# The sort's first counting pass and prefix sum moved into the first projection steps of a graph-attention kernel

## The chip, the cores and the metric

The kernel runs on one core of one Trainium2 chip. The metric is the device time of one execution in microseconds; the time before is the median of three runs. Engines: TensorE (PE; PEld is its weight load), VectorE (DVE), ScalarE (ACT), GpSimd (POOL) and SyncE (SP), which issues most DMAs; GpSimd issues the indirect ones.

## What is computed

50000 nodes of 256 features, 12500 edges. With q from the rows x[src] and k, v from x[dst], both with the edge features, the reference takes softmax over the edges of each src node, sums, and closes with node-wise layers:

```python
Q  = concat([h_n[src], h_e], -1) @ Wq_w + Wq_b
KV = concat([h_n[dst], h_e], -1) @ Wkv_w + Wkv_b        # K, V of 4 heads x 64
scores = sum(Q * K, -1) / sqrt(64)
attn = softmax of scores over the edges with the same src
out = segment_sum(attn * V, src) @ Wo_w + Wo_b
h = layernorm(h_n + out); h = layernorm(h + ffn(h)); x = layernorm(x + h)
```

## The kernel before, in words

Three stages with a barrier behind each: project_stage computes, for every edge, V (256), four scores and the key (src) as one row and scatters the rows into edge_rows in the order of src; attend_stage does softmax and sums over neighbouring rows; node_stage runs all nodes through the output layers. Only project_stage is touched.

**Its sort.** The edges stand as 98 columns (T) of 128. A key is split into a high digit (128 values) and a low one (LOWS = 391). one_hot(i) on VectorE makes two bf16 tiles for a column, one_low (128x391, line 626) and one_high (128x128, line 627), in a ring of eight; count(i) on TensorE (line 443) adds their product to p_seen, the histogram in PSUM. The first pass counts all 98 columns, 0 to T-1. Then comes the prefix sum: a scan of p_seen on VectorE (line 645), a product with tri on TensorE (line 468), four small VectorE instructions, and line 470, which puts the start places back into p_seen by a product with ident. The second pass is the search: find(t) (lines 454, 455, 443) picks each edge's place out of p_seen by seen_hi (ScalarE, line 545) and seen_lo (VectorE, line 678), and adds column t to p_seen again; take (line 688) reads the places into pos, prepare(t) (lines 667, 671, one_hot) makes the next column ready, places(g) casts the places of a group to integers (line 554). A find waits for the take of the one ahead, and seen_high for the count of the one ahead.

**Its projection.** 25 groups (NGE) of four columns (J); the last has two. A loop step g of TensorE has four blocks of twelve 128x512 matmuls (project, lines 411 to 413: q and k, two halves each), 48 of 128x256 for V (values, lines 425 to 427), 16 tiny ones for the scores (line 435), six turns of group g+1 (line 399, transposes of the gathered rows into p_t, two buffers), and four finds. Each turn is followed by in_hi on ScalarE (line 522, high) and in_lo on VectorE (line 633, low). GpSimd gathers the x rows of group s+2 (line 344, eight indirect DMAs) and scatters the rows of group s-1 (line 356, four), and subtracts weights (weight_low, line 363). There are three row buffers (KEEP).

**Its order.** All engines run their own list in order, written out by hand, with semaphores. In the lead-in VectorE makes 98 one-hot pairs with six lows of group 0 between them, then the prefix sum; the loop follows. GpSimd: gather(0), weight_low(0), weight_low(1), gather(1). SyncE loads digit rows (high_bc, key_bc, lines 268, 270) two steps ahead and the node stage's weights in steps 1 and 4 (W_AT).

Of the kernel before, what the change touches and what calls it, by code (L numbers as in the profile page):

```python
# [13 lines left out]
P = 128  # L14
# [10 lines left out]
T = 98  # L25
# [14 lines left out]
KEEP = 3  # L40
# [15 lines left out]
def columns_of(g):  # L56

    return min(J, T - g * J)

# [35 lines left out]
def project_stage(nc, x, src, dst, edge_attr, wq, bq, wkv, bkv, wo, w1, w2, columns, broadcasts,  # L95
                  node_wts, wo_sb, ident, key_row, high_row, place_of_node, edge_rows):

    with ExitStack() as ctx:
# [24 lines left out]
        key_i = sb("key_i", [P, P], I32)  # L123
        dst_i = sb("dst_i", [P, P], I32)
        key_f = sb("key_f", [P, P])
        dst_f = sb("dst_f", [P, P])
        high_i = sb("high_i", [P, P], I32)
        high_f = sb("high_f", [P, P])
        rest_f = sb("rest_f", [P, P])
        less_f = sb("less_f", [P, P])  # L130
        low_f = sb("low_f", [P, P])
# [32 lines left out]
        q_sb = sb("q_sb", [P, KD, GE])  # L164
        qk = sb("qk", [P, KD, GE])
        row = sb("row", [P, KEEP, J, ROW])
# [54 lines left out]
        W_AT = (1, 4)  # L221
# [26 lines left out]
        def _(sp):  # L248
# [50 lines left out]
            for s in range(NGE):  # L299
                if s == 0:  # L300
                    sp.wait_ge(s_place, 1)
                    sp.dma_start(place_of_node.rearrange("(p n) -> p n", n=LOWS), place_i[:]).then_inc(s_put, 16)
                if s in W_AT:
# [4 lines left out]
                if s + 2 < NGE:  # L308
                    attr(s + 2)
                    digit_rows(s + 2)  # L310
# [6 lines left out]
        def _(pool):  # L317
            pool.memset(key_i[:], PAD_KEY).then_inc(s_pad, 1)
            pool.memset(dst_i[:], 0).then_inc(s_pad, 1)
# [57 lines left out]

        @block.tensor
        def _(pe):
            pe.wait_ge(s_const, 5)  # L380
            pe.wait_ge(s_dig, 8)
            for i, tile in enumerate((key_f, dst_f, high_f, low_f)):
                mm = pe.transpose(p_t[0][:, i * P:(i + 1) * P], tile[:], ident[:])
            mm.then_inc(s_dturn, 1)
# [31 lines left out]
            def values(g, i):  # L416

                u = g % 2
                if g >= 1:
                    pe.wait_ge(e_vo, vo_count(g - 1) - 1 + i)  # L420
                for j in range(2 * i, min(2 * i + 2, columns_of(g))):
                    acc = p_v[i][:, (j % 2) * D:(j % 2 + 1) * D]
                    for n, (k, c) in enumerate(((2, 4), (3, 5), (0, 2), (1, 3))):
                        hi, lo = in_hi[:, u, c, j * P:(j + 1) * P], in_lo[:, u, c, j * P:(j + 1) * P]
                        pe.matmul(acc, hi, wkv_hi[:, k, D:2 * D], start=(n == 0), stop=False)
                        pe.matmul(acc, hi, wkv_lo[:, k, D:2 * D], start=False, stop=False)
                        mm = pe.matmul(acc, lo, wkv_hi[:, k, D:2 * D], start=False, stop=(n == 3))
                mm.then_inc(e_v, 1)
# [30 lines left out]
            def find_k(s, k):  # L459
                if 0 <= s < NGE and k < columns_of(s):  # L460
                    find(s * J + k)
# [5 lines left out]
            pe.wait_ge(s_base, 1)  # L467
            pe.matmul(p_at[:, 0:1], tri[:], upto[:, LOWS - 1:LOWS], start=True, stop=True).then_inc(s_bef, 1)
            pe.wait_ge(s_base, 4)
            pe.matmul(p_seen[:, 0:LOWS], ident[:], zeros[:], start=True, stop=True,  # L470
                      skip_group_check=True).then_inc(s_hist, 1)
# [3 lines left out]
            for g in range(NGE):  # L475
# [3 lines left out]
                else:  # L479
                    pe.wait_ge(e_so, g)  # L480
                project(g, p_q, wq_hi, wq_lo, 0, qparts, e_q)
                if nxt:
                    turn(g + 1, 0)
                find_k(g, 0)
# [3 lines left out]
                if nxt:  # L488
                    turn(g + 1, 1)
                pe.wait_ge(e_qs, 2 * g + 1)  # L490
# [3 lines left out]
                find_k(g, 1)  # L494
                pe.wait_ge(e_qk, 2 * g + 1)
                project(g, p_k, wkv_hi, wkv_lo, P, kparts, e_k)
                if nxt:
                    turn(g + 1, 3)
                values(g, 0)
                if nxt:  # L500
                    turn(g + 1, 4)
                scores(g)
                find_k(g, 2)
                if columns_of(g) > 2:
                    values(g, 1)
                if nxt:
                    turn(g + 1, 5)
                find_k(g, 3)

        @block.scalar  # L510
        def _(act):
# [12 lines left out]
            def q_out(g, m):  # L524
                n = columns_of(g) * P
                act.wait_ge(e_q, 2 * g + m + 1)
                if g >= 1:
                    act.wait_ge(e_qk, 2 * g - 1 + m)
                act.activation(q_sb[:, m, 0:n], p_q[:, 0:n], ACT.Identity, bias=bq_c[:, m:m + 1]).then_inc(e_qs, 1)
# [17 lines left out]
            def seen_k(s, k):  # L547
                if s < NGE and k < columns_of(s):
                    seen_high(s * J + k)

# [6 lines left out]
            for i in range(NC):  # L557
                high(0, i)
            for g in range(NGE):
                nxt = g + 1 < NGE  # L560
                seen_k(g, 0)
# [3 lines left out]
                if g >= 1:  # L565
                    places(g - 1)
                seen_k(g, 1)
                if nxt:
                    high(g + 1, 1)
                q_out(g, 1)  # L570
                if nxt:
                    high(g + 1, 2)
                seen_k(g, 2)
                if nxt:
                    high(g + 1, 3)
                    high(g + 1, 4)
                scores_out(g)
                seen_k(g, 3)
                if nxt:
                    high(g + 1, 5)  # L580
                if g - 1 in W_AT:
# [3 lines left out]
            places(NGE - 1)  # L585

        @block.vector
        def _(dve):
# [5 lines left out]
            dve.tensor_copy(key_f[:], key_i[:]).then_inc(s_dig, 1)  # L594
            dve.tensor_copy(dst_f[:], dst_i[:]).then_inc(s_dig, 1)
            dve.wait_ge(s_dig, 2)
            dve.tensor_scalar(high_i[:], key_f[:], 0.5, 1.0 / LOWS, ALU.add, ALU.mult).then_inc(s_dig, 1)
            dve.wait_ge(s_dig, 3)
            dve.tensor_copy(high_f[:], high_i[:]).then_inc(s_dig, 1)
            dve.wait_ge(s_dig, 4)  # L600
            dve.scalar_tensor_tensor(out=rest_f[:], in0=high_f[:], scalar=-float(LOWS), in1=key_f[:],
                                     op0=ALU.mult, op1=ALU.add).then_inc(s_dig, 1)
            dve.wait_ge(s_dig, 5)
            dve.tensor_scalar(less_f[:], rest_f[:], 0.0, None, ALU.is_lt).then_inc(s_dig, 1)
            dve.wait_ge(s_dig, 6)
            dve.tensor_tensor(high_f[:], high_f[:], less_f[:], ALU.subtract).then_inc(s_dig, 1)
            dve.scalar_tensor_tensor(out=low_f[:], in0=less_f[:], scalar=float(LOWS), in1=rest_f[:],
                                     op0=ALU.mult, op1=ALU.add).then_inc(s_dig, 1)
            dve.wait_ge(s_dig, 8)
            dve.tensor_copy(high_b[:], high_f[:]).then_inc(s_dig, 1)  # L610

            dve.wait_ge(s_dturn, 1)
            dve.tensor_copy(key_c[:], p_t[0][:, 0:T]).then_inc(s_col, 1)
            dve.tensor_scalar(src_at[:], p_t[0][:, 0:T], float(N_NODES - 1), None, ALU.min).then_inc(s_col, 1)
            dve.tensor_copy(dst_at[:], p_t[0][:, P:P + T]).then_inc(s_col, 1)
# [881 lines left out]
```

## Time and profile before

| | us |
|---|---|
| median of three runs | 3301.99 (3301.61 to 3303.94) |
| profiled execution | 3299.99 |
| its span, first to last instruction | 3298.3 |
| project_stage in it, to the barrier's end | about 642.6 |

Over the whole span the page gives TensorE 95% busy, VectorE 78%, ScalarE 54%, GpSimd 49%, and a mean granted TensorE clock of 0.972. These are averages over stages with different limits; the stage in question is read from windows and from the order in time. A row of the timeline has the start in us, the duration, engine, line, operation, output<-inputs, shapes and count; in brackets the idle time of the engine before it and what ended it. Matmuls overlap, so the distance of two starts tells more than a duration.

### The profile page before, as it was taken

How to read it: one execution, taken by the hardware profiler on the slowest of the kernel's cores; microseconds unless marked ns; L12 is line 12 of the kernel's file. 1: busy time of each engine (PE TensorE's matmuls, PEld its weight loads, DVE VectorE, ACT ScalarE, POOL GpSimd, SP SyncE). 2: the span in 40 equal slices, each digit the busy share in tenths (PEclk: the TensorE clock that was granted, in tenths of full speed). 3: DMA queues.
4: the chain of work that ended last, by engine and by line, in shares of the span. 5: the costliest groups of instructions: out<-in, count | busy, mean ns of one | idle time of the engine just before them, and what ended most of it. 6: DMA issues, size and time to landing. Idle time of an engine off the chain costs nothing. (4 is left out here: it accounts for less than half of the span.)

```text
span 3298.3 us, 54278 instructions
## 1 busy us (share of the span) xinstructions
PE 3126.8 (95%) x15325; PEld 2555.0 (77%) x15325; DVE 2567.0 (78%) x6656; ACT 1780.4 (54%) x3028; POOL 1626.3 (49%) x1128
## 2 busy tenths in 40 slices
PE   6999999757599999999999999999999999999997
PEld 3888888645488888888888888888888888888886
DVE  8666665444478888888888888888888888888887
ACT  1332222100156666666666666666666666666665
POOL 4554544222355555555555555555555555555551
PEclk8999999878799999999999999999999999999998
DMA  3433333257311111111111111111111111111111
GB/s 101 127 111 110 111 107 108 57 152 218 110 31 44 45 54 44 55 43 44 55 44 54 44 43 55 44 49 49 44 55 43 45 53 44 55 43 44 54 44 41
DMA packets 161321, 220.75 MB, mean 67 GB/s; under 512 B 64897, under 2 KB 114115, under 8 KB 161233
## 3 DMA queue, kind: packets, MB, share of 16 engines
q1 hardware_dynamic: 128304, 169.30, 17.4%
q0 software_dynamic: 32928, 50.34, 5.0%
q8 instruction: 48, 0.79, 0.1%
q14 instruction: 41, 0.33, 0.0%
HBM read 181.43 MB, written 77.82 MB: 79 GB/s over the span
## 5 line engine op out<-in xcount | busy, mean ns | idle before, releaser
L1334 DVE TENSOR_TENSOR a_lo<-a,a_hi 128x512 fp32r<-128x512 f32 (+1 forms) x784 | 759.9, 970 | 284.7 <-ACT a_hi L1292 280.8
L1286 ACT ACTIVATE a<-p_a,b_c 128x512 f32<-128x512 f32 (+1 forms) x784 | 539.0, 687 | 678.9 <-PE p_a L1203 618.9
L1157 POOL DMA_INDIRECT z<-attn_rows,slot x392 | 474.4, 1210 | 455.9 <-ACT z L1275 348.2
L1216 PE MATMUL p_f<-a_hi,w_hi 128*128 128x512 f32 x1568 | 633.7, 404 | 0.2 <-DVE t_sb L1345 0.2
L1198 PE MATMUL p_a<-h_hi,w_hi 128*128 128x512 f32 x1568 | 630.7, 402 | 1.6 <-ACT h_hi L1321 1.6
L1199 PE MATMUL p_a<-h_hi,w_lo 128*128 128x512 f32 x1568 | 621.4, 396 | 0.0
L1218 PE MATMUL p_f<-a_hi,w_lo 128*128 128x512 f32 x1568 | 620.9, 396 | 0.0
L1292 ACT ACTIVATE a_hi<-a 128x512 fp32r<-128x512 f32 (+1 forms) x784 | 494.8, 631 | 72.2 <-ACT a L1286 0.7
L1203 PE MATMUL p_a<-h_lo,w_hi 128*128 128x512 f32 x1568 | 493.6, 396 | 0.0
L1222 PE MATMUL p_f<-a_lo,w_hi 128*128 128x512 f32 x1568 | 492.7, 395 | 0.0
L1167 POOL TENSOR_TENSOR x<-xt,be_r 128x1024 f32<-128x1024 f32 x98 | 236.0, 2409 | 453.0 <-DVE r L1449 453.0
L1174 POOL TENSOR_TENSOR h_lo<-h,h_hi 128x512 fp32r<-128x512 f32 x196 | 290.2, 1501 | 214.2 <-ACT h_hi L1321 214.2
L1216 PEld LDWEIGHTS p_f<-a_hi,w_hi 128*128 128x128 f32 x1568 | 295.6, 189 | 80.3 <-DVE t_sb L1345 15.2
L1203 PEld LDWEIGHTS p_a<-h_lo,w_hi 128*128 128x128 f32 x1568 | 295.8, 189 | 71.8 <-POOL h_lo L1174 0.4
L1222 PEld LDWEIGHTS p_f<-a_lo,w_hi 128*128 128x128 f32 x1568 | 295.4, 189 | 71.3
L1198 PEld LDWEIGHTS p_a<-h_hi,w_hi 128*128 128x128 f32 x1568 | 296.4, 189 | 69.5 <-ACT h_hi L1321 2.0
L1199 PEld LDWEIGHTS p_a<-h_hi,w_lo 128*128 128x128 f32 x1568 | 296.7, 189 | 67.1
L1218 PEld LDWEIGHTS p_f<-a_hi,w_lo 128*128 128x128 f32 x1568 | 295.7, 189 | 64.9
L1181 POOL TENSOR_TENSOR z<-xt,z 128x1024 f32<-128x1024 f32 x98 | 278.6, 2843 | 1.5 <-DMA z<-attn_rows,slot 1.5
L522 ACT ACTIVATE in_hi<-p_t 128x512 fp32r<-128x512 f32 (+1 forms) x150 | 88.2, 588 | 291.8 <-PE p_t L399 291.8
L1275 ACT ACTIVATE z<-bo_r 128x1024 f32<-128x1024 f32 x98 | 102.3, 1045 | 204.4 <-PEq L748 204.4
L344 POOL DMA_INDIRECT got<-in_x_dram,src_at x98 | 94.8, 967 | 238.0 <-PE p_t L399 206.8
(178 smaller groups left out, 5181.6 us busy)
## 6 DMA issues: line engine op xcount, KB each, us to landing
xt<-in_x_dram SPq DMA_DIRECT2D x97, 512.0 KB, 4.1
out_dram<-o SPq DMA_DIRECT2D x97, 512.0 KB, 4.8
got<-in_edge_attr_dram SPq DMA_DIRECT2D x24, 512.0 KB, 3.9
vt<-edge_rows SPq DMA_DIRECT2D x24, 512.0 KB, 5.6
fade_b<-fade_rows SPq DMA_DIRECT2D x96, 128.0 KB, 4.3
attn_rows<-y SPq DMA_DIRECT2D x24, 512.0 KB, 3.7
z<-attn_rows,slot POOLq DMA_INDIRECT x392, 2.6
key_bc<-key_row SPq DMA_DIRECT2D x24, 256.0 KB, 4.0
```

Of the source, the lines that this page charges most:

```text
L1157: pool.indirect_dma_start(z[0:q, u, j, :], None, attn_rows, bass.IndirectOffsetOnAxis(ap=slot[0:q, u, j:j + 1], axis=0), bounds_check=E_PA ...
L1174: pool.tensor_tensor(h_lo[:, 1 - u, k, 0:n], h32[:, 1 - u, k, 0:n], h_hi[:, 1 - u, k, 0:n].bitcast(F32), ALU.subtract).then_inc(n_hlo, 1)
L1181: pool.tensor_tensor(z[0:q, u, :, :], xt[0:q, u, :, :], z[0:q, u, :, :], ALU.add).then_inc(n_u, 1)
L1198: pe.matmul(p_a[f % 2][:, 0:n], hi, h_hi[:, u, k, 0:n], start=(k == 0), stop=False)
L1199: pe.matmul(p_a[f % 2][:, 0:n], lo, h_hi[:, u, k, 0:n], start=False, stop=False)
L1203: mm = pe.matmul(p_a[f % 2][:, 0:n], w1_hi[:, k, f * P:(f + 1) * P], h_lo[:, u, k, 0:n], start=False, stop=(k == KD - 1))
L1216: pe.matmul(p_f[m][:, 0:n], w2_hi[:, f, m * P:(m + 1) * P], a_hi[:, s, 0:n], start=(f == 0), stop=False)
L1218: pe.matmul(p_f[m][:, 0:n], w2_lo[:, f, m * P:(m + 1) * P], a_hi[:, s, 0:n], start=False, stop=False)
L1222: mm = pe.matmul(p_f[m][:, 0:n], w2_hi[:, f, m * P:(m + 1) * P], a_lo[:, s, 0:n], start=False, stop=(f == NF - 1))
L1286: act.activation(a32[:, s, 0:n], p_a[f % 2][:, 0:n], ACT.Gelu, bias=b1_c[:, f:f + 1]).then_inc(n_a32, 1)
L1292: act.activation(a_hi[:, s, 0:n], a32[:, s, 0:n], ACT.Copy).then_inc(n_ahi, 1)
L1334: dve.tensor_tensor(a_lo[:, s, 0:n], a32[:, s, 0:n], a_hi[:, s, 0:n].bitcast(F32), ALU.subtract).then_inc(n_alo, 1)
```

## The change

- sort_schedule() hands out the work to eight spots in each loop step. BEFORE_LOOP = 32 columns are counted ahead of the loop, the other 66 in spots 0 to 16, four a spot (17 spots, the last with two). Spot 17 (step 2) has the scan and line 468's product, spot 18 line 470's; from spot 19 on the search runs, one find a spot until it has caught up (t = 0 to 24 in steps 2 to 5, a few more in step 6), then at every second spot, one group ahead of its use.
- The six turns of group 0 come behind the 32 counts, not among them; VectorE makes columns 32 to 37 between the lows.
- The digits are transposed in two halves: key and dst first, so that src_at and dst_at are ready earlier. On GpSimd weight_low(0) comes first, then gather(0), weight_low(1), gather(1).
- values is cut into four calls, with scores behind the third; scatters follow the schedule; KEEP is 5; q_sb has one buffer, and eight small tiles share memory with qk.
- The node stage's weights are loaded in steps 9 and 12; digit rows when the search has passed a group.

```diff
-KEEP = 3
+KEEP = 5
+SPOTS = 8
+BEFORE_LOOP = 32
+PER_SPOT = 4
+AHEAD_MADE = BEFORE_LOOP + NC
+def sort_schedule():
+    counted, searched = {}, {}
+    n = 0
+    for t in range(BEFORE_LOOP, T, PER_SPOT):
+        counted[n] = list(range(t, min(t + PER_SPOT, T)))
+        n += 1
+    prefix = n
+    n, t = n + 2, 0
+    while t < T:
+        behind = t < J * (n // SPOTS + 1)
+        if t < J * (n // SPOTS + 2) and (behind or n % 2 == 0):
+            searched[n] = t
+            t += 1
+        n += 1
+    return counted, prefix, searched
...
-        W_AT = (1, 4)
+        W_AT = (9, 12)
...
-            pool.wait_ge(s_col, 5)
+            pool.wait_ge(s_const, 5)
+            weight_low(0)
+            pool.wait_ge(s_col, 2)
             gather(0)
-            weight_low(0)
             weight_low(1)
             gather(1)
...
-                if s >= 1:
-                    scatter(s - 1)
+                for g in range(NGE):
+                    if max(g + 1, placed[g] // SPOTS) == s or (s == NGE and max(g + 1, placed[g] // SPOTS) > s):
+                        scatter(g)
...
-            pe.wait_ge(s_dig, 8)
-            for i, tile in enumerate((key_f, dst_f, high_f, low_f)):
-                mm = pe.transpose(p_t[0][:, i * P:(i + 1) * P], tile[:], ident[:])
-            mm.then_inc(s_dturn, 1)
+            for k, (ready, pair) in enumerate(((2, (key_f, dst_f)), (8, (high_f, rest_f)))):
+                pe.wait_ge(s_dig, ready)
+                for i, tile in enumerate(pair):
+                    mm = pe.transpose(p_t[k][:, i * P:(i + 1) * P], tile, ident[:])
+                mm.then_inc(s_dturn, 1)
...
+            def spot(n):
+                for t in counted.get(n, ()):
+                    count(t, False)
+                if n == prefix:
+                    pe.wait_ge(s_base, 1)
+                    pe.matmul(p_at[:, 0:1], tri[:], upto[:, LOWS - 1:LOWS], start=True, stop=True).then_inc(s_bef, 1)
+                if n == prefix + 1:
+                    pe.wait_ge(s_base, 4)
+                    pe.matmul(p_seen[:, 0:LOWS], ident[:], zeros[:], start=True, stop=True,
+                              skip_group_check=True).then_inc(s_hist, 1)
+                if n in searched:
+                    find(searched[n])
-            for t in range(T):
+            for t in range(BEFORE_LOOP):
                 count(t, t == 0)
-                if t >= 40 and t % 8 == 0 and (t - 40) // 8 < NC:
-                    turn(0, (t - 40) // 8)
...
+            for i in range(NC):
+                turn(0, i)
...
+            def spot(n):
+                if n == prefix:
+                    sum_lows()
+                if n == prefix + 1:
+                    first_places()
+                    prepare(0)
                 if n in searched:
+                    t = searched[n]
                     seen_low(t)
                     if t >= 1:
                         take(t - 1)
                     if t + 1 < T:
                         prepare(t + 1)
+                if n == spot_of[T]:
+                    take(T - 1)
+                for t in counted.get(n + 1, ()):
+                    if t >= AHEAD_MADE:
+                        one_hot(t)
```

TensorE's step after the change, in order (each arrow is a spot): project q0, turn 0, →0, project k0, turn 1, →1, project q1, turn 2, →2, project k1, turn 3, →3, values 0, turn 4, →4, values 1, →5, values 2, scores, turn 5, →6, values 3, →7.

## Rows read from the trace of the kernel before

**Rows 1.** Windows: us, busy us (count) by engine, clock, DMA share, GB/s
```profile
12.27:63.55 51.28, 38.64 (x121) 12.72 (x121) 50.81 (x202) 5.49 (x7) 27.89 (x23) 0.83 0.35 94
63.55:68.35 4.80, 2.83 (x7) 1.65 (x7) 3.90 (x12) 0.00 (x0) 2.84 (x3) 0.50 0.34 108
68.35:625.20 556.85, 556.11 (x3541) 484.46 (x3541) 338.08 (x934) 165.75 (x361) 264.68 (x266) 1.00 0.33 105
642.80:3298.30 2655.50, 2517.43 (x11569) 2045.39 (x11569) 2164.66 (x5477) 1604.29 (x2650) 1322.09 (x813) 0.97 0.20 58
```
**Rows 2.** TensorE's waits, 67 to 642 us: total, times, longest
```profile
PE p_at L454 <- DVE pos L688: 1.1, 3, 0.4
```
**Rows 3.** Timeline of the lead-in: start, duration, engine, line, operation
```profile
10.45 1.06 ACT L513 ACTIVATE wq_hi<-st_q 128x1024 fp32r<-128x1024 f32 x1 [8.34 <-DMA st_q<-in_L_gnn_Wq_w_dram]
12.81 10.55 PE L443 MATMUL p_seen<-one_low,one_high 128*128 128x391 bf16 x25 [1.54 <-DVE one_high L627]
21.74 0.98 POOL L344 DMA_INDIRECT got<-in_x_dram,dst_at  x1 [0.30 <-issue]
22.78 2.38 POOL L363 TENSOR_TENSOR wq_lo<-st_q,wq_hi 128x1024 fp32r<-128x1024 f32 x1
25.12 4.51 POOL L363 TENSOR_TENSOR wkv_lo<-st_w,wkv_hi 128x2048 fp32r<-128x2048 f32 x1
25.20 4.48 DVE L627 TENSOR_SCALAR one_high<-iota_h,high_c 128x128 bf16<-128x128 bf16 x1
```
**Rows 4.** Timeline: the first turn of group 0 and its low
```profile
36.49 1.06 PE L399 MATMUL p_t<-ident,got 128*128 128x128 f32 x4
...
38.29 0.69 DVE L633 TENSOR_TENSOR in_lo<-p_t,in_hi 128x512 fp32r<-128x512 f32 x1 [0.47 <-ACT in_hi L522]
```
**Rows 5.** Timeline: re-seeding of p_seen and the loop's first block
```profile
66.68 1.67 PE L470 MATMUL p_seen<-zeros,ident 128*128 128x391 f32 x2 [0.91 <-DVE zeros L651]
...
69.00 0.63 PE L413 MATMUL p_q<-in_hi,wq_lo 128*128 128x512 f32 x1
69.43 0.63 PE L411 MATMUL p_q<-in_hi,wq_hi 128*128 128x512 f32 x1
```
**Rows 6.** Timeline: V, turn, find and block at full clock
```profile
602.23 0.28 PE L427 MATMUL p_v<-wkv_hi,in_lo 128*128 128x256 f32 x1
602.35 0.60 PE L399 MATMUL p_t<-ident,got 128*128 128x128 f32 x4
602.78 0.33 PE L454 MATMUL p_at<-seen_hi,high_at 128*128 128x391 bf16 x1
...
603.51 0.39 PE L412 MATMUL p_q<-in_lo,wq_hi 128*128 128x512 f32 x1
603.74 0.39 PE L413 MATMUL p_q<-in_hi,wq_lo 128*128 128x512 f32 x1
```
**Rows 7.** Timeline: one find waits for the find ahead
```profile
624.67 0.33 PE L454 MATMUL p_at<-seen_hi,high_at 128*128 128x391 bf16 x1
625.37 0.50 ACT L545 ACTIVATE seen_hi<-p_seen 128x391 bf16<-128x391 f32 x1
625.90 0.57 DVE L678 TENSOR_TENSOR seen_lo<-p_seen,seen_hi 128x391 bf16<-128x391 f32 x1 [0.19 <-ACT seen_hi L545]
626.38 0.61 DVE L688 CUSTOM_DVE_ANT_0 junk<-p_at,one_low,twin 128x391 bf16<-128x391 f32 x1
627.15 0.33 PE L454 MATMUL p_at<-seen_hi,high_at 128*128 128x391 bf16 x1 [0.38 <-DVE pos L688]
627.43 0.25 DVE L627 TENSOR_SCALAR one_high<-iota_h,high_c 128x128 bf16<-128x128 bf16 x1
```
**Rows 8.** Timeline: the end of the stage
```profile
636.30 0.18 ACT L538 ACTIVATE row<-p_q 128x8 f32<-128x8 f32 x1 [5.01 <-PE p_q L435]
637.32 0.97 POOL L356 DMA_INDIRECT edge_rows<-row,pos_i  x1 [4.88 <-ACT pos_i L554]
```
**Rows 9.** Timeline: first gather issue in the loop
```profile
92.36 0.95 POOL L344 DMA_INDIRECT got<-in_x_dram,src_at  x1 [25.30 <-PE p_t L399]
```

More of the change, by code:

```diff
@@ L220, in project_stage, with placed_at @@
         w_order = ("q", "kv", "1", "2")
-        W_AT = (1, 4)
+        W_AT = (9, 12)
+        counted, prefix, searched = sort_schedule()
+        spot_of = {t: n for n, t in searched.items()}
+        spot_of[T] = max(searched) + 1
+        placed = {g: spot_of[min(g * J + J, T)] + 1 for g in range(NGE)}
+        END = NGE * SPOTS
+        def placed_at(n):
+            return [g for g in range(NGE) if min(placed[g], END) == n]
         SEEDED = T + 1
@@ L299, in _ @@
             for s in range(NGE):
-                if s == 0:
+                if s == prefix // SPOTS + 1:
                     sp.wait_ge(s_place, 1)
                     sp.dma_start(place_of_node.rearrange("(p n) -> p n", n=LOWS), place_i[:]).then_inc(s_put, 16)
+                if s + 2 < NGE:
+                    attr(s + 2)
+                for g in range(2, NGE):
+                    if spot_of[(g - 2) * J + J - 1] // SPOTS == s:
+                        digit_rows(g)
                 if s in W_AT:
@@ L489, in _ @@
                     turn(g + 1, 1)
+                spot(n + 1)
                 pe.wait_ge(e_qs, 2 * g + 1)
@@ L498, in _ @@
                     turn(g + 1, 3)
+                spot(n + 3)
                 values(g, 0)
@@ L558, in _ @@
                 high(0, i)
+            def spot(n):
+                if n in searched:
+                    seen_high(searched[n])
+                for g in placed_at(n):
+                    places(g)
             for g in range(NGE):
                 nxt = g + 1 < NGE
-                seen_k(g, 0)
+                n = g * SPOTS
+                spot(n)
                 q_out(g, 0)
@@ L584, in _ @@
                     act.activation(wts[w_order[n + 2]][0][:], staged(w_order[n + 2]), ACT.Copy).then_inc(s_whi, 1)
-            places(NGE - 1)
+            for g in placed_at(END):
+                places(g)
         @block.vector
@@ L637, in _ @@
             dve.wait_ge(s_iota, 5)
-            for t in range(T):
+            for t in range(BEFORE_LOOP):
                 one_hot(t)
-                if t >= 44 and (t - 44) % 8 == 0 and (t - 44) // 8 < NC:
-                    low(0, (t - 44) // 8)
-            dve.wait_ge(s_hist, T)
-            dve.wait_ge(s_zero, 4)
-            dve.tensor_tensor_scan(upto[:], p_seen[:, 0:LOWS], zeros[:], 0.0, ALU.add, ALU.add).then_inc(s_base, 1)
-            dve.tensor_scalar(place[:], p_seen[:, 0:LOWS], 0.0, float(NO_EDGE), ALU.is_equal,
-                              ALU.mult).then_inc(s_base, 1)
@@ L655, in _, with sum_lows @@
-            dve.wait_ge(s_base, 5)
-            dve.tensor_scalar(place_i[:], place[:], -1.0, None, ALU.add).then_inc(s_place, 1)
-            dve.wait_ge(s_small, 16 * (4 + len(columns) + len(broadcasts)))
+            for i in range(NC):
+                low(0, i)
+                one_hot(BEFORE_LOOP + i)
+            dve.wait_ge(s_small, 16 * (4 + len(columns) + len(broadcasts)))
+            def sum_lows():
+                dve.wait_ge(s_hist, T)
+                dve.wait_ge(s_zero, 4)
+                dve.tensor_tensor_scan(upto[:], p_seen[:, 0:LOWS], zeros[:], 0.0, ALU.add, ALU.add).then_inc(s_base, 1)
+                dve.tensor_scalar(place[:], p_seen[:, 0:LOWS], 0.0, float(NO_EDGE), ALU.is_equal,
+                                  ALU.mult).then_inc(s_base, 1)
@@ new lines, in first_places @@
+            def first_places():
+                dve.wait_ge(s_bef, 1)
+                dve.tensor_copy(before[:, 0:1], p_at[:, 0:1]).then_inc(s_base, 1)
+                dve.wait_ge(s_base, 3)
+                dve.scalar_tensor_tensor(out=zeros[:], in0=upto[:], scalar=before[:, 0:1], in1=p_seen[:, 0:LOWS],
+                                         op0=ALU.add, op1=ALU.subtract).then_inc(s_base, 1)
+                dve.scalar_tensor_tensor(out=place[:], in0=upto[:], scalar=before[:, 0:1], in1=place[:],
+                                         op0=ALU.add, op1=ALU.add).then_inc(s_base, 1)
+                dve.wait_ge(s_base, 5)
+                dve.tensor_scalar(place_i[:], place[:], -1.0, None, ALU.add).then_inc(s_place, 1)
```

160 lines of the change are left out of this document (75 added, 85 removed).

## The prediction, made before the change was run

> **What bounds the kernel now.** I read the busy time of stretches first. The stage that the change touches (project_stage) ends at 642.6 us; the 2656 us behind it are other stages behind a barrier, which the diff leaves alone. So the question is when that barrier is reached. The stage has a lead-in and a loop [rows 1]. In the lead-in (12.27 to 63.55) VectorE is busy 50.81 of 51.28 us and TensorE's matmuls cover less: VectorE's one-hot pairs set the pace. From 68.35 to 625.2 (24 loop steps, 23.20 us each) TensorE is busy 556.11 of 556.85 us, VectorE only 338.08. The list of TensorE's waits from 67 us to the stage's end holds 1.1 us for VectorE's pos, and nothing else inside the loop [rows 2]. So the loop is TensorE's, and anything put on TensorE there costs its full pitch, while VectorE has 23.20 - 14.09 = 9.1 us free a step. The change moves VectorE-bound work out of the lead-in into a TensorE-bound loop: it wins one-hot pairs and pays matmuls.
>
> **The lead-in, removed part.** Before, the loop's first own matmul could begin at 66.68 + 1.67 = 68.35, when the re-seeding matmul of line 470 was through [rows 5]. After, I rebuild its start step by step.
> - weight_low(0) now stands ahead of gather(0) on GpSimd. It needs wq_hi, which ScalarE ends at 10.45 + 1.06 = 11.51 [rows 3]; with 2.38 us it ends at 13.9. VectorE's quick forms stand still meanwhile (one_high took 4.48 us beside GpSimd's 4.51 [rows 3]), so the one-hots begin at about 14.0 rather than 12.27. The stall itself only changes place, from 22.78 to 11.5; before it cost one-hots, now it costs their start. The new transposes of the digits in two halves (key and dst first) lie inside that stall and cost nothing; without it they would delay the one-hots by about 0.5 us.
> - gather(0), eight issues of 0.98 + 0.30 us [rows 3, 9] = 10.2 us, ends at 24.1; weight_low(1), 4.51, at 28.6.
> - VectorE: 25 counts stand in 10.55 us [rows 3], 0.42 us a pair. By 24.1 it has made 24 of 32; then it is held to 28.6 again; eight more end at 32.1, the 32nd count at 32.5.
> - Then six turns of group 0 with six lows, two PSUM buffers deep. A turn at the granted clock of 0.5 took 1.06 us, and from its start to the end of its low it was 38.29 + 0.69 - 36.49 = 2.49 us [rows 4]. Turn 2 waits for low 0, turn 4 for low 2, turn 5 for low 3: 32.5 + 2 x 2.49 + 0.7 (the second chain runs one low behind) = 38.2, plus about 0.85 for turn 5: 39.0. At full clock the chain is about 0.5 us shorter, 37.8. The lows 4 and 5 lie behind project's first block.
> - Start of the loop's matmuls 39.0 instead of 68.35: **29.3 us won**. gather(1) follows weight_low(1), 28.6 + 10 + about 3 to land = 42; its turn comes behind the first block at about 43: hidden by 1 us.
>
> **The loop, added part.** (a) 66 counts. In the loop the last V matmul, the turn and the find stand at 602.23, 602.35, 602.78 and the block's second matmul at 603.51, its third 0.23 later [rows 6]; so the block began at 603.28, the find's three matmuls took 0.50 us and one of 391 columns has a pitch of 0.167, not its recorded 0.33. 66 x 0.167 = **11.0 us**. (b) The prefix sum's two fp32 products: line 470 took 1.67 us at clock 0.5 [rows 1, 5], half that at full clock, and I put 0.4 for line 468: **1.2 us**. Their inputs come from VectorE in time: the scan needs the last count (spot 16) and low(3,0), some 2.3 us after that turn, while TensorE has a 12-matmul block (12 x 0.233 = 2.8 us [rows 6]) and a turn ahead of it. If that cover were gone: 2 us once. (c) The search. From spot 19 on it takes one find a spot until it has caught up: 25 finds crowded into steps 2 to 5 (t = 0 to 24), later every second spot. Each find waits for the one ahead through ScalarE (seen_hi), VectorE (seen_lo, take): undisturbed, find start to find start was 627.15 - 624.67 = 2.48 us [rows 7]. TensorE's own distance is 0.50 plus what lies between the spots: block and turn 3.75, V and turn 0.5 + 1.41 + 0.44 = 2.35, one V alone (12 x 0.12) 1.91, V, scores and turn over 4. So of eight spots, three fall short: by 0.13 (3 to 4), 0.57 (4 to 5) and 0.57 (6 to 7). Counted over the schedule: 1.3 us in steps 2 and 3 each, 0.7 in step 4, 0.1 in step 5, 3.4 in all; low() ahead of seen_low on VectorE adds a little: **3.8 us**. What is queued behind a waiting find is all of TensorE's loop, so these count in full. The far bound is one missed 0.6 us in some 20 finds, 12 us. (d) Saved: the 1.1 us of waits [rows 2], most of them in the short last step. (e) The clock: before, the block ran at a pitch of 0.43 until 70.3 [rows 5]; after, it starts less warmed up; I add 0.3 us, at most 2.
>
> **VectorE in the counting steps** (0 and 1): 32 pairs x 0.42 = 13.4 us come in, four finds go, each 627.43 + 0.25 - 625.90 = 1.8 us [rows 7]. 14.1 + 13.4 - 7.1 = 20.4 us, against TensorE's 23.2 + 32 x 0.167 - 4 x 0.50 = 26.5. In-order it also fits: with a ring of eight a spot's pairs can be made one spot ahead, and the tightest (spot 5) has them some 1.5 us early. So free. GpSimd: a step of catching up has a gather of eight and two scatters of four, 16 x 1.28 = 20.5 us of 25; the gather comes first and has a whole step to land, so free; five row buffers cover the scatters' lag of three steps. SP's row loads are issued four finds, about 10 us, ahead and land in about 4. The two weight loads (steps 9 and 12 for 1 and 4) meet the same slack as before.
>
> **The tail.** Before, the last scatter waited for the last take and the cast of its places: scores were out at 636.30 + 0.18, the scatter started at 637.32 [rows 8]. After, the places are ready steps earlier: **0.5 us** won.
>
> **Sum**, against the profiled execution (span 3298.3, time 3299.99): -29.3 + 11.0 + 1.2 + 3.8 - 1.1 + 0.3 - 0.5 = -14.6 us, span 3283.7. The median shown, 3301.99, lies 2.0 above the profiled execution; from it, **3287.4 us**, 0.44% faster.
>
> **A rule weighed.** GpSimd issued its gathers at 0.98 us beside the one-hots of the lead-in and at 0.95 in the loop [rows 3, 9]: 0.03 us each. The Trainium skill, "SBUF — State Buffer", section "Who interferes with whom" and its note on the trap where VectorE blocks DMAs, says that a VectorE instruction in a two-port mode locks GpSimd out of the shared ports, so that it cannot write descriptors; it tells of a DMA of 620 ns that took 3100. By that, the gathers in the counting steps, which get 32 pairs of quick instructions each, would be stretched. The trace agrees for arithmetic on GpSimd (the 4.48 us), but not for the gathers.
>
> **Rivals.**
> 1. *The crowded search costs more.* Every find of steps 2 to 5 meets a VectorE that is at a low, a multiply or a value row: some 0.3 to 0.6 us each in 20 finds, 5 to 8 us over my term. For it: VectorE carries eight finds a step, 14.1 + 7.1 = 21.2 of 25 us. Against it: five of eight distances are over 3.7. Time 3293 to 3296. 15%.
> 2. *A count costs its record, not its pitch:* 0.33 us, another 11 us: 3298, no change by measurement. For it, only the record; rows 6 speak against. With (1) on top of a late start of the loop it lands there too. 7%.
> 3. *Gathers stretched.* It decides where eight issues fill a counting step: over 26.5 / 8 = 3.3 us each, against 0.98. Then TensorE waits at each first turn, for two or three steps about 3 us: 3295. The page named above has it near that point. 3%.
> 4. *Slower: counting spots starve TensorE.* If VectorE cannot have four pairs ready per spot, TensorE waits in each of 17 spots, and the granted clock falls to 1.2 GHz as it did from 63.55 to 68.35 (0.50 [rows 1]), where it waited for every count. A block at 0.43 instead of 0.233 [rows 5, 6] costs 12 x 0.2 = 2.4 us; 13 such blocks or their like and the waits make 35 us: 3322. It decides from a pair price of about (26.5 - 7.0) / 32 = 0.61 us; measured 0.42, but 2.4 and 4.5 where GpSimd computes, and no such work lies in these steps any more. 8%.
> 5. *More is won:* the crowd's waits vanish behind other waits and the turns run at full clock: 3283 to 3284. 7%.
> My forecast (won 11 to 17 us) has 60%.
>
> **How the numbers follow.** Own terms: the loop's start 37.8 to 41 (-1.2, +2), the crowd 3.4 to 12 (-0.4, +8), clock +1.7. The range 3282.5 to 3296.5 takes in the forecast, rivals 1, 3 and 5 and leaves out 2 and 4. A measurement of this kernel can tell some 0.2% from no change, 6.6 us: below 3295.4 is faster. Faster 0.76 (forecast, 5, most of 1 and 3, less a little for what I have not seen), same 0.14, slower 0.10.
>
> **What would show it.** Right: the first L411 at 38 to 40 us; steps 0 and 1 of 26.5 us; TensorE's waits 3 to 5 us, for pos, in steps 2 to 5, none from step 7; the barrier at about 628 rather than 642.6; everything behind it shifted only. Wrong: TensorE waiting for one_high in the loop, a granted clock below 1 between 50 and 600, waits for got, or a pitch of the counts other than 0.167.

## The result and the profile after

The changed kernel takes **3309.38 us** (median of 13 runs, 3302.93 to 3315.18), the kernel before, beside it on the same chip, 3301.61 us (13 runs). The ratio is 1.0023, 95% interval 1.0015 to 1.0032: slower by 0.2 to 0.3%, where 14.6 us less had been forecast. The profiled execution took 3303.92 us, span 3302.2.

The busy time of stretches, the changed kernel (columns as in [rows 1]; the five stretches are the lead-in, the loop through the crowd, which is the steps in which the search catches up, then steady steps, the end of the stage, the next stage):

```profile
12.27:39.22 26.95, 17.56 (x58) 7.76 (x57) 23.54 (x78) 4.90 (x6) 22.64 (x17) 0.82 0.54 148
39.22:196.09 156.87, 153.80 (x949) 129.52 (x948) 115.78 (x381) 41.77 (x91) 67.07 (x70) 0.99 0.32 97
200.00:600.00 400.00, 389.28 (x2451) 335.83 (x2449) 235.51 (x653) 117.30 (x253) 199.35 (x200) 1.00 0.35 109
641.80:651.48 9.68, 0.00 (x0) 0.00 (x0) 0.00 (x0) 0.00 (x0) 0.97 (x1) 0.50 0.08 28
651.48:870.84 219.36, 131.60 (x593) 111.57 (x593) 106.20 (x137) 1.26 (x4) 47.11 (x29) 0.79 0.66 180
```

The same of the kernel before, for steady steps and the next stage:

```profile
200.00:600.00 400.00, 399.65 (x2565) 348.99 (x2565) 243.60 (x667) 119.10 (x261) 198.61 (x202) 1.00 0.34 107
...
642.62:866.37 223.75, 134.75 (x593) 113.07 (x593) 106.31 (x137) 1.26 (x3) 47.12 (x29) 0.78 0.65 177
```

In steady steps TensorE is idle 10.7 of 400 us where it was idle 0.35, at the full granted clock in both. Nothing of the counting is left there: what idles it is the search.

The lead-in as a whole came as forecast. Its timeline, against [rows 3 to 5]:

```profile
12.09 2.35 POOL L389 TENSOR_TENSOR wq_lo<-st_q,wq_hi 128x1024 fp32r<-128x1024 f32 x1 [8.35 <-ACT wq_hi L554]
...
14.78 11.46 PE L472 MATMUL p_seen<-one_low,one_high 128*128 128x391 bf16 x29 [2.25 <-DVE one_high L676]
...
23.78 1.27 POOL L370 DMA_INDIRECT got<-in_x_dram,dst_at  x1 [0.30 <-issue]
...
26.55 4.50 POOL L389 TENSOR_TENSOR wkv_lo<-st_w,wkv_hi 128x2048 fp32r<-128x2048 f32 x1
31.17 1.30 PE L472 MATMUL p_seen<-one_low,one_high 128*128 128x391 bf16 x3 [4.93 <-DVE one_high L676]
...
39.22 0.78 PE L440 MATMUL p_q<-in_hi,wq_hi 128*128 128x512 f32 x1
```

The loop starts at 39.22 (forecast 39.0, before 68.35). The cast of the scores' row stands at the same place of every step, behind the third of the four V blocks, so the distance of two of them is the length of a step; here for steps 0, 4, 7, 22 and 24:

```profile
64.89 0.19 ACT L579 ACTIVATE row<-p_q 128x16 f32<-128x16 f32 x1 [5.19 <-PE p_q L464]
...
171.52 0.19 ACT L579 ACTIVATE row<-p_q 128x16 f32<-128x16 f32 x1 [2.49 <-PE p_q L464]
...
244.75 0.19 ACT L579 ACTIVATE row<-p_q 128x16 f32<-128x16 f32 x1 [3.93 <-PE p_q L464]
...
605.74 0.19 ACT L579 ACTIVATE row<-p_q 128x16 f32<-128x16 f32 x1 [3.96 <-PE p_q L464]
...
639.56 0.18 ACT L579 ACTIVATE row<-p_q 128x8 f32<-128x8 f32 x1 [4.50 <-PE p_q L464]
```

Steps 1 to 4 take 26.71, 26.23, 26.86 and 26.83 us. From step 7 to 22 they take (605.74 - 244.75) / 15 = 24.07 us each, where the kernel before had 23.17: **0.9 us more in every steady step**. The last row comes at 639.56, 3.3 us later than the 636.30 of [rows 8], where the forecast's terms up to there gave 14.1 earlier.

One find of a steady step (in spot 4, behind the fourth turn), the rows of its chain:

```profile
525.22 0.60 PE L428 MATMUL p_t<-ident,got 128*128 128x128 f32 x4
...
525.42 0.75 DVE L772 SCALAR_TENSOR_TENSOR qk<-p_k,bk_c,q_sb 128x512 f32<-128x512 f32 x1 [1.85 <-PE p_k L442]
...
525.86 0.60 ACT L563 ACTIVATE in_hi<-p_t 128x512 fp32r<-128x512 f32 x1 [2.92 <-PE p_t L428]
...
526.35 0.49 ACT L586 ACTIVATE seen_hi<-p_seen 128x391 bf16<-128x391 f32 x1
...
526.49 0.69 DVE L682 TENSOR_TENSOR in_lo<-p_t,in_hi 128x512 fp32r<-128x512 f32 x1 [0.32 <-ACT in_hi L563]
...
527.07 0.60 PE L428 MATMUL p_t<-ident,got 128*128 128x128 f32 x4
...
527.10 0.56 DVE L731 TENSOR_TENSOR seen_lo<-p_seen,seen_hi 128x391 bf16<-128x391 f32 x1
...
527.57 0.62 DVE L741 CUSTOM_DVE_ANT_0 junk<-p_at,one_low,twin 128x391 bf16<-128x391 f32 x1
...
528.34 0.33 PE L483 MATMUL p_at<-seen_hi,high_at 128*128 128x391 bf16 x1 [0.67 <-DVE pos L741]
```

The turn at 525.22 feeds in_hi on ScalarE and in_lo on VectorE. Both engines' programs have them ahead of the search's part of spot 4, so seen_lo and take come behind: 528.34 - 525.22 = 3.12 us from turn to find. TensorE has only the turn, one value block and another turn in between, 527.07 + 0.44 - 525.22 = 2.29. It stands 0.83, of which the record shows 0.67, since the turn's record (0.60) is longer than its pitch (0.44). Both queues have a part in it: seen_hi, itself behind in_hi on ScalarE, ends at 526.35 + 0.49 = 526.84, and seen_lo starts at 527.10. So VectorE's order alone holds the find back by 0.26 us (an estimate from these rows; no run turned one queue alone), and the rest hangs on ScalarE's as well.

TensorE's waits over the stage, against [rows 2]:

```profile
PE p_at L483 <- DVE pos L741: 14.7, 27, 0.7
```

By stretch, 8 of them with 2.9 us lie in the crowd (to 171.6 us), and 19 with 11.8 us behind it, one in each step from 5 to 23 (0.16 in step 5, 0.65 or 0.67 in each of steps 6 to 22, 0.46 in step 23):

```profile
PE p_at L483 <- DVE pos L741: 2.9, 8, 0.6
```

```profile
PE p_at L483 <- DVE pos L741: 11.8, 19, 0.7
```

And the end of the stage on GpSimd, against [rows 8], with the row of the kernel before behind it:

```profile
640.59 0.97 POOL L382 DMA_INDIRECT edge_rows<-row,pos_i  x1 [4.18 <-ACT row L579]
641.86 0.97 POOL L382 DMA_INDIRECT edge_rows<-row,pos_i  x1 [0.30 <-issue]
651.48 0.18 POOL L931 MEMSET prev<- 128x98 f32 x1 [8.65 <-POOLq L121]
```

```profile
642.62 0.19 POOL L859 MEMSET prev<- 128x98 f32 x1 [3.06 <-POOLq L98]
```

Between the last scatter's issue and the first operation of the next stage GpSimd lets 8.65 us go by, 3.06 before: **5.6 us for which the forecast had no term**.

### The profile page after: what moved, and what is told of

Same layout as the page of the kernel before. It is cut to its first block and busy times, and to the rows that moved or that the text cites. A ratio compares the mean times of both kernels' runs of the same rounds, so it can differ in the third digit from the quotient of the medians.

```text
span 3302.2 us, 54277 instructions
## 1 busy us (share of the span) xinstructions
PE 3117.6 (94%) x15325; PEld 2555.8 (77%) x15325; DVE 2562.9 (78%) x6656; ACT 1780.2 (54%) x3028; POOL 1626.2 (49%) x1128
## 5 line engine op out<-in xcount | busy, mean ns | idle before, releaser
L1382 ACT ACTIVATE o<-r,nmr,ya 128x256 f32<-128x256 f32 x392 | 202.3, 587 | 5.0 <-DVE nmr L1485 5.0
```

## The experiments

The times stand against the kernel before, run in turn with them (3300.0 to 3301.6 us). "Last row" is the last scores row (639.56 in the changed kernel), "end" GpSimd's stretch behind its last scatter (8.65).

**1. The changed kernel again** (a_again).

> The changed kernel once more, nothing edited. Two things are asked. (1) Its loop: both theories expect steps 7 to 22 at 24.06 us against 23.17 before, with one wait of TensorE for pos of 0.66 us a step; it is fixed by the order of work. (2) The barrier: in the profile so far 8.6 us lay between GpSimd's last scatter and its next stage, 3.1 us before. Theory A (the change itself makes the barrier late): again 8 to 9 us. Theory B (it varies by itself from one execution to the next, and the runs of the changed kernel spread over 12 us for that or a like reason): another value, 3 to 15 us. Median about 3309 us.

3308.84 us, ratio 1.0028 (1.0018 to 1.0037). Waits on pos 14.7 us in 27, end 8.6, steady steps 24.06. Both losses belong to the program, not to an execution.

**2. The third of the steady finds from spot 4 to spot 3** (f3).

```diff
-        if t < J * (n // SPOTS + 2) and (behind or n % 2 == 0):
+        if t < J * (n // SPOTS + 2) and (behind or n % SPOTS in (0, 2, 3, 6)):
```

> The steady finds in spots 0, 2, 3, 6 of a step and not 0, 2, 4, 6; nothing else. Theory A (a find in spot 4 stands behind low 3 on VectorE: turn 3, high, low, seen_lo and take last 3.1 us from the start of the turn, while TensorE has only one V of 1.4 us and a turn): the wait goes, steps 23.2 us, TensorE's waits for pos only in steps 2 to 4, the last scores 14 us earlier (625 us), median 3295. Rival B (cutting V into four calls and moving the scores is what costs, wherever the find stands): step stays near 24.0, median 3309.

3296.91 us, ratio 0.9991 (0.9982 to 1.0001), not told from the kernel before by this interval but 12.5 us under the changed one; last row 628.71. Steady steps 23.20, waits on pos 3.8 us in 10: the 2.9 in 8 of the crowd and two more. The last row was expected at 625; four steps kept it back, 23.55, 25.36, 23.56 and 25.35 us, those in which GpSimd computes a low part of the node weights and those right behind. There (duration in the second column):

```profile
327.05 5.44 DVE L724 SCALAR_TENSOR_TENSOR junk_d<-key_bc,key_c,below 128x128 bf16<-128x128 f32 x1
327.75 4.59 POOL L389 TENSOR_TENSOR w_lo<-st_w,w_hi 128x2048 fp32r<-128x2048 f32 x1
```

VectorE's twin comparison, 0.35 us elsewhere, stands until GpSimd's operation is through, and a find waits for what is queued behind it. That wait is short; what costs more is the low granted clock that follows it (the row of the wait, and the window behind it):

```profile
336.51 0.33 PE L483 MATMUL p_at<-seen_hi,high_at 128*128 128x391 bf16 x1 [0.46 <-DVE pos L741]
```

```profile
337.20:340.60 3.40, 3.40 (x16) 3.11 (x15) 1.52 (x3) 0.50 (x1) 2.49 (x4) 0.52 0.88 198
```

TensorE is busy for all of these 3.4 us at 1.2 GHz instead of 2.4, which loses 1.7; with the 0.46 of the wait that is about the 25.36 - 23.20 = 2.16 of the step. That the wait is what lowered the clock is not shown.

**3. The same, and while catching up only five of eight spots** (f3_five).

```diff
+        if t < J * (n // SPOTS + 2) and n % SPOTS in ((0, 1, 2, 3, 6) if behind else (0, 2, 3, 6)):
```

> As the one with steady finds in 0, 2, 3, 6, and while the search catches up it uses only spots 0, 1, 2, 3, 6, five a step, never two spots too near. Theory A (a find needs 2.5 us from the last one, and the crowd in steps 2 to 5 pays for it): no wait of TensorE for pos in the loop at all, another 3.5 us less, last scores at 621 to 622 us, median 3291. Rival (the crowd cost nothing that is not hidden, or later catching up makes the scatters late): no better than the other, 3295 or more.

3290.46 us, ratio **0.9970** (0.9957 to 0.9982), last row 620.28: faster than both kernels. One wait on pos is left (0.5 us). The fifth find makes steps 23.72 instead of 23.20, which is its three matmuls, due in any case. The end is 7.67 here.

**4. The move nearly undone** (count92): `BEFORE_LOOP = 92`, the changed order of the loop kept.

> The changed kernel's loop, but 92 columns counted ahead of it rather than 32: the move of the work is all but undone, the new order of the loop stays. Theory A (the move itself wins what was worked out: 60 pairs at 0.41 us on VectorE against 60 counts at 0.167 us on TensorE and the crowd): the loop starts near 64 us, steps 23.2 + 0.9 us from the start, last scores near 650 us, 10 to 12 us slower than the changed kernel, median 3320. Rival B (the move wins nothing, the counts in the loop cost as much as they save): within 2 us of the changed kernel.

3313.78 us, ratio 1.0039 (1.0025 to 1.0054), last row 649.98 (expected near 650). So the move itself wins 649.98 - 639.56 = 10.4 us up to the last row, and the steady steps' loss is there without it (24.05 us, waits 15.5 in 25). By the median it is only 4.4 us, where 10 to 12 were expected: the end came out short, 2.67, with a gap of 1.74 ahead of the last scatter, so that the next stage starts 5.9 us after the changed kernel's.

**5. The order of the queues turned round** (swap_both): the search's part of spot 4 ahead of in_hi and in_lo.

```diff
                 spot(n + 3)
+                spot(n + 4)
                 if nxt:
                     high(g + 1, 3)
-                spot(n + 4)
-                if nxt:
                     high(g + 1, 4)
...
                 multiply(g, 1)
+                spot(n + 4)
                 if nxt:
                     low(g + 1, 3)
-                spot(n + 4)
-                if nxt:
                     low(g + 1, 4)
```

> The changed kernel with one thing turned round and nothing moved between steps: in the middle of each step ScalarE and VectorE do the search's part of spot 4 (rounded counts; low counts, take, next one-hot) ahead of the fourth in_hi and in_lo, not behind them. TensorE's program is the changed kernel's. Theory A (the steady 24.06 us step is 23.17 plus a stall because the find in spot 4 hangs on the turn that stands one value block before it: turn, in_hi, in_lo, low counts, take = 3.12 us against 2.29 us of TensorE's own work): the chain no longer holds the turn, so steady steps fall to 23.2 us, the waits of the finds on pos fall from 14.7 us to the 3.8 us of the crowd, last scores row near 626, time 13 to 15 us under the changed kernel: 3295. Rival B (finds on every second spot keep VectorE or the find chain itself too busy, whatever the order): steps stay near 24.0 and the time within 4 us of the changed kernel. The two steps that hold a weight_low may come out up to 2.2 us longer than the others, as they did with the finds in spots 0, 2, 3, 6; then 3297 to 3299.

3296.3 us, ratio 0.9984 (0.9974 to 0.9993), last row 626.80, steady steps 23.20, TensorE's waits:

```profile
PE p_at L483 <- DVE pos L740: 4.0, 7, 0.8
```

The same spot in a steady step; seen_lo now stands ahead of both lows, and the find has no wait:

```profile
493.02 0.60 PE L428 MATMUL p_t<-ident,got 128*128 128x128 f32 x4
...
493.89 0.56 DVE L730 TENSOR_TENSOR seen_lo<-p_seen,seen_hi 128x391 bf16<-128x391 f32 x1
...
494.89 0.60 PE L428 MATMUL p_t<-ident,got 128*128 128x128 f32 x4
...
495.32 0.33 PE L483 MATMUL p_at<-seen_hi,high_at 128*128 128x391 bf16 x1
...
495.57 1.28 DVE L681 TENSOR_TENSOR in_lo<-p_t,in_hi 128x512 fp32r<-128x512 f32 x2
```

TensorE's program is the changed kernel's, to the instruction; only two engines' orders differ, and 12.8 us of the last row are back, although the first row comes 1.2 us later and steps 2 to 4 take 0.2 to 0.3 us more each. This is the run that names the cause: the order in the two queues together.

**6. Finds in the odd spots** (odd): `n % 2 == 1` in the line of experiment 2.

> The changed kernel with the steady finds in spots 1, 3, 5, 7 in place of 0, 2, 4, 6; the crowd of the first search steps is the same. Same count of finds and the same even spacing; only where they stand against the turns differs. Theory A (it is the in_lo ahead of the search's part on VectorE that counts): spots 5 and 7 both stand one value block (1.41 us) behind a turn, with the in_lo of that turn ahead of them on VectorE. Each then waits 3.12 us less the 0.44 of the turn and the 1.41 of the block less 0.17, about 1.1 us, against 0.65 once a step in the changed kernel: steady steps near 25.4 us, pos waits near 3.8 + 17 x 2.2 = 41 us, time 20 to 24 us over the changed kernel, 3329 to 3333. Rival B (every second spot is too dense as such): the same density gives the same 24.06 us and 3309.

3351.51 us, ratio 1.0152 (1.0132 to 1.0173), last row 677.62. Steady steps 25.73 (expected 25.4), waits on pos 45.9 us in 44 (expected 41). The recorded wait at spot 5 is the one worked out, 1.1:

```profile
517.92 0.33 PE L483 MATMUL p_at<-seen_hi,high_at 128*128 128x391 bf16 x1 [1.11 <-DVE pos L741]
```

Same number of finds, same even spacing, three times the loss: theory A's direction and its wait hold, rival B falls. The time was put 20 us too low. Of that, a wait costs some 0.2 us more than its record (2.55 us a step for two of 1.1); the two weight steps hold a wait of 3.0 us each and take 27.64 and 29.69 us, and one behind them takes 27.20. Behind the second of these waits the clock stood at 1.2 GHz for 10.2 us, from about 432 on (5.1 us lost); behind the first it did not fall. And the kernel caught up later, so steps 5 and 6 take 26.72 and 26.25.

**7. 16 small memsets more on GpSimd, early** (pad16).

> The changed kernel with 16 memsets of 128x1 more on GpSimd right behind the second gather, where it idles; nothing else. About the 8.65 us from GpSimd's last scatter to the next stage (3.06 before; 2.7 where only the counting was moved back). Theory C (it hangs on where the instructions of GpSimd's program happen to lie): the shift changes it by over 1 us. Theory D (it hangs on the transfers that GpSimd has handed out, or on the work before it): it stays at 8.6 us. Steps and the time else as the changed kernel's.

3311.71 us, ratio 1.0036 (1.0026 to 1.0046), end 8.64. Theory C falls.

**8. One GpSimd operation more behind the last scatter** (fill5).

> The changed kernel with one GpSimd operation more behind its last scatter: the low part of the fourth weight computed a second time (4.6 us by its row), the same values. Theory E (GpSimd's end of stage waits for something that comes by itself at its time, such as a fetch or a transfer): the 4.6 us disappear in the 8.65 us, the next stage starts within 1 us of 651.5. Theory F (the 8.65 us are work of GpSimd's own that starts when its last instruction ends): the next stage starts 4.6 us later, near 656, and the time is 4.6 us longer.

3313.81 us, ratio 1.0034 (1.0018 to 1.0050).

```profile
641.56 0.97 POOL L382 DMA_INDIRECT edge_rows<-row,pos_i  x1 [0.30 <-issue]
642.54 4.51 POOL L407 TENSOR_TENSOR w_lo<-st_w,w_hi 128x2048 fp32r<-128x2048 f32 x1
655.70 0.19 POOL L934 MEMSET prev<- 128x98 f32 x1 [8.64 <-POOLq L121]
```

The next stage starts at 655.70, 4.2 us later than in the changed kernel: the 8.64 us begin anew behind the added operation and wait for nothing that comes by itself. Theory E falls, F holds.

**9. Experiment 4 with the changed kernel's order of gathers and scatters** (count92_late).

```diff
-                    if max(g + 1, placed[g] // SPOTS) == s or (s == NGE and max(g + 1, placed[g] // SPOTS) > s):
+                    if {0: 3, 1: 3, 2: 4, 3: 4}.get(g, g + 1) == s:
```

> The kernel with 92 counts ahead of the loop (GpSimd's end of stage there: 2.67 us behind the last scatter, and a gap of 1.74 ahead of it), with one thing changed: GpSimd hands out its gathers and scatters in the order of the changed kernel (48 gathers, 8 scatters, 8 gathers, 8 scatters, then 8 and 4), not in that of the kernel before (32 gathers, 4 scatters, then 8 and 4). Theory G (the long end of stage comes from the order in which the queue got its gathers and scatters, the only thing that sets the long and the short cases apart so far): the end goes from 2.7 to 8.6 us, the gap of 1.74 ahead of the last scatter is 0.30 again, and the time is 4 to 5 us longer, near 3318. Rival H (it is something else of the changed search): 2.7 us stays, and 3314.

3319.15 us (two runs), ratio 1.0060 (1.0041 to 1.0078). Experiment 4, then this one:

```profile
651.01 0.97 POOL L382 DMA_INDIRECT edge_rows<-row,pos_i  x1 [4.18 <-ACT row L579]
653.72 0.96 POOL L382 DMA_INDIRECT edge_rows<-row,pos_i  x1 [1.74 <-issue]
657.35 0.18 POOL L931 MEMSET prev<- 128x98 f32 x1 [2.67 <-POOLq L121]
```

```profile
650.55 0.97 POOL L382 DMA_INDIRECT edge_rows<-row,pos_i  x1 [4.19 <-ACT row L579]
651.83 0.97 POOL L382 DMA_INDIRECT edge_rows<-row,pos_i  x1 [0.30 <-issue]
661.44 0.18 POOL L931 MEMSET prev<- 128x98 f32 x1 [8.65 <-POOLq L121]
```

Nothing but the place of three early groups of scatters in GpSimd's order was changed (the first held back by two steps, the second and third by one; the edit lists a fourth, which keeps its step), some 500 us ahead, and the end went from 2.67 to 8.65 us, the gap from 1.74 to 0.30.

**10. Part of that order in the kernel before** (before_late): the first group's scatters together with the second's.

> The kernel before the change, with one thing of the changed one: GpSimd hands out the scatters of the first group of four tiles together with those of the second, one step later (40 gathers, 8 scatters, then 8 and 4; before 32 gathers, 4 scatters, 8 and 4). No scatter is on the path in these steps. Theory G (the order of gathers and scatters early in the stage sets how long GpSimd's end of stage takes): the end, 3.06 us here, comes out at 7 to 9 us, the next stage starts 4 to 6 us later than at 642.6, and the time is 4 to 6 us longer, 3306. Rival H' (it takes the order together with the other things of the changed program): 3.1 us stays, time within 2 us of the kernel before.

3300.32 us, ratio 0.9999 (0.9990 to 1.0009), end 3.12. Expected 7 to 9: missed. One group held back by one step is not enough; in experiment 9 three groups were, the first by two steps. Which of these it takes is open.

**11. Experiment 2 with the node weights' low parts in four operations each** (f3_parts): `lo`, the staged weight and `hi` are taken 512 columns at a time.

> The kernel with steady finds in spots 0, 2, 3, 6 (3296.9 us), with GpSimd's two low parts of the node weights computed in four operations of 128x512 each in place of one of 128x2048 (4.59 us). There two steps took 25.36 us and two 23.55, and a twin comparison of VectorE stood 5.44 us beside the one of 4.59. Theory K (VectorE's operation is held until the GpSimd operation beside it ends, so the length of one operation is the price): the twin comparison takes at most about 1.6 us, the two steps fall to 23.2 to 23.6, time 4 us less, 3293. Rival L (the two share the port all the time and only the sum counts): steps stay at 25.3 and the time at 3297.

3298.28 us, ratio 0.9994 (0.9985 to 1.0003), last row 629.14; the two steps are still 25.3 us.

```profile
326.72 5.84 DVE L730 SCALAR_TENSOR_TENSOR junk_d<-key_bc,key_c,below 128x128 bf16<-128x128 f32 x1
...
327.39 5.00 POOL L392 TENSOR_TENSOR w_lo<-st_w,w_hi 128x512 fp32r<-128x512 f32 x4
```

VectorE's operation stands through all four (5.84 us against 5.44): theory K falls, and in four pieces without space between them the work held it no shorter.

**12. Experiment 3 with 24 counts ahead of the loop, and the parts of 11** (best24).

> The best kernel so far (finds in spots 0, 1, 2, 3, 6 while catching up, then 0, 2, 3, 6; 3290.5 us) with 24 counts ahead of the loop in place of 32 and the low parts of the node weights in four operations each. The 8 counts cost 11.46 / 29 = 0.40 us each ahead of the loop and 0.167 in it: 1.9 us less, if the lead-in's next limit (the low part of wkv, ended at 31.05, and the turns behind it) lets it; the one step of 24.33 falls to 23.2, 1.1 us. Together 3287.5. If the weight's low part or the gathers hold the loop's start, or the search starts too late to catch up, 3289 to 3291.

3293.35 us, ratio 0.9979 (0.9970 to 0.9988), last row 623.57; expected at best 3287.5, at worst 3291: missed. The loop starts at 35.80, 3.4 us earlier than with 32. TensorE then waits 4.51 us for the first gather (the lead-in's next limit). The search starts two spots later: step 2 takes 25.5 us against 24.3. Of the steps with or behind a weight's low part, steps 12, 14 and 15 take 25.2, 24.2 and 25.5 against 23.7, 23.7 and 24.3, step 15 with some 3.4 us at 1.2 GHz. Experiment 3 stays the best.

## Why the prediction was wrong

**The lead-in: right in its sum.** weight_low(0) at 12.09 with 2.35 us, one-hots from 14, the loop at 39.22 against 39.0. Two parts were off against each other: gather(0) took 11.9 us instead of 10.2, and 29 counts, not 24, were through when weight_low(1) began.

**Prices in the loop: right for the counts, short for the clock.** In step 0 four counts begin at 44.52, and the next block's second matmul stands at 45.43: (45.43 - 44.52 - 0.233) / 4 = 0.169 us each against 0.167. The granted clock is full from 43.2, so the loop's first 4.0 us run at 1.2 GHz, where before it was the 2.0 us from 68.35 on: 1.0 us more in all, and term (e) had 0.3. Rivals 2 and 4 did not occur.

**The crowd, term (c): nearly right.** Its recorded waits are 2.9 us in 8 where 3.8 was forecast; with some 0.2 us more than the record for each it cost about 4.5. Rival 1 had VectorE's low in the way at the right price, 0.3 to 0.6 us a find, but only in the crowd.

**The failed step: "later every second spot", and "none from step 7".** The distance a find needs was taken from [rows 7], 2.48 us from find to find, which comes from the kernel's last step, where VectorE had nothing else in its queue. Two spots lie further apart than that (5.2 to 7.0 us from find to find in this trace), so the term was zero. But the find of spot 4 does not hang on the find before it. It hangs on the fourth turn, one value block ahead, through in_hi, behind which ScalarE's program puts seen_hi, and in_lo, behind which VectorE's puts seen_lo and take. "low() ahead of seen_low on VectorE adds a little" named it for the crowd and gave it no price for the other steps. It is 0.89 us in each of the 17 steps from 6 to 22, some 0.4 in step 5 and 0.6 in step 23 (their records, 0.16 and 0.46, and 0.2 more each): **16.1 us**. Experiment 5 takes it away by the queues' order alone, experiment 2 by the spot, experiment 6 doubles the places and gets the wait worked out for them.

**The second miss: the end of the stage.** "Everything behind it shifted only" is wrong by 5.6 us. That it follows the order of gathers and scatters is shown in the kernel with 92 counts ahead (experiment 9), and that it starts with the end of GpSimd's last instruction (8). Why it does, and from which order on, stays open (10).

**The tail: wrong by 0.5 us.** The scatter starts 640.59 - 639.56 = 1.03 us behind the row, as before (1.02). Its releaser is now the scores' row itself, so the cast of the places, which the profile named before, had cost nothing.

**Term (d), "most of them in the short last step", and the weights' "same slack as before": wrong.** Two of the three waits of [rows 2] stand in steps 3 and 6 (0.38 us at 142.54, 0.35 at 212.59), where ScalarE makes the high part of a node weight (1.91 us) ahead of seen_hi; those two steps took 23.68 and 23.73 us, 0.5 more than the others. With the wait of 0.38 in the last step the change saved some 1.6 us, not 1.1. Moved to steps 9 and 12, the weights cost nothing in the changed kernel, 5 us in experiment 2, most of it at the low clock, and 0.6 in experiment 5, which has no stall either; what sets this is not shown.

The account, from the profiled executions: the next stage starts at 651.48, 8.9 us later than before, where 14.6 earlier was forecast. 16.1 (the finds of spot 4) + 0.7 (crowd) + 0.2 (loop's start) + 0.7 (clock) - 0.5 (term d) + 5.6 (end) + 0.5 (tail) = 23.3 for these 23.5. The medians differ by 7.8. The profiled executions differ by only 3.9, as the next stage took 219.4 us in the one and 223.8 in the other. It varied from 219 to 227 over the runs of this study, and the same program, the changed kernel, had 219.4 here and 227.3 in experiment 1: a spread, not an effect.

**The rule of the Trainium skill, weighed again.** The eight gathers of the lead-in took 1.13 to 1.27 us beside the one-hots, and the next eight, most of them without, 0.94 to 0.99. The Trainium skill, "SBUF — State Buffer", section "Who interferes with whom", calls the shared port pair an exclusive lock between VectorE and GpSimd. By that rule issues beside quick instructions of VectorE would be held; this trace agrees in direction, at a fifth to a third more. But the kernel before has eight gathers beside the same one-hots at 0.97 to 1.14 us, six of them under 1.0, so the one-hots alone do not account for it, and what does is open. In the counting steps of the loop the issues were at 0.94 to 0.99 again with one of 1.21, so rival 3 did not come about.

## What to carry to other kernels

When a small chain through several engines is strewn into a TensorE-bound loop, its price at each place is not its own length. It is the length of the chain from the last TensorE product that stands ahead of it in any queue it passes, less the work that TensorE has from there to the consumer (here 3.12 less 2.29 us). Write that sum for each place, the sparse ones too, since they recur every step; here moving one find by one spot, or two lines in two queues, was worth 11 to 13 us up to the last row, as much as the move of the counting (10.4).

## What the runs showed of the hardware that was not expected

- GpSimd's end of a stage took 2.67, 3.06, 3.12, 7.67 or 8.65 us behind its last indirect transfer (8.64 or 8.65 in nine runs with the changed order), with 294 such transfers in the stage; reordering early ones moved it by 6 us (experiment 9). It started anew behind an operation added after them (experiment 8).
- A comparison of VectorE with an accumulated result, 0.35 us alone, stood 5.44 us beside one GpSimd operation of 4.59, and 5.84 through four back to back of 5.00 together.
- A wait of 0.46 us, in a loop otherwise full, was followed by 3.4 us at 1.2 GHz (experiment 2, twice). The 0.67 us waits of the changed kernel, one a step, never were: between 60 and 640 us its clock stays at 2.4 GHz. Nor does the length of a wait alone decide it: behind one of 1.32 us in experiment 12 and one of 3.02 in experiment 6 the clock stayed full, behind one of 2.99 in experiment 6 it fell.
- A wait in TensorE's records is some 0.2 us shorter than what it costs: 0.89 us a step for 0.67 recorded, 2.55 for two of 1.1 (experiment 6).
